# Third attention of a two-layer decoder: four of sixteen copies of turned probabilities, and the first mask addition, given to VectorE

## The edit

VectorE adds the mask of group 0, between its scaling of group 0 and of group 1. Of the turned probabilities, VectorE copies out groups 3, 7, 11 and 15, each two places behind the scaling in its loop; ScalarE keeps the other twelve. The loop of VectorE gets one more pass, in which group 15 is copied; the reciprocals of the last tile (`inverse(TT - 1)`) still stand behind the loop.

```diff
@@ gpsimd
-                for g in range(GROUPS):
+                for g in range(1, GROUPS):
                     pool.wait_ge(sem["scaled_ready"], g + 1)
@@ scalar, attention(n)
-                        if n == 2 and g >= 1:
+                        if n == 2 and g % QUADS:
                             evacuate(g - 1)
-                    if n == 2:
-                        evacuate(GROUPS - 1)
@@ vector, attention(n)
+                    def first_mask():
+                        dve.wait_ge(sem["scaled_ready"], 1)
+                        keep = mask_in[:].bitcast(F32)[:, 0:1, :].to_broadcast([P, 4, S])
+                        dve.tensor_tensor(scaled[0], scaled[0], keep, ALU.add).then_inc(sem["masked_ready"], 1)
+
                     def evacuate(g):
                         dve.wait_ge(sem["probsT_ps"], GROUPS * n + g + 1)
@@
-                    for g in range(GROUPS + (1 if n == 2 else 2)):
+                    for g in range(GROUPS + 2):
                         if n == 2:
                             if g < GROUPS:
                                 scale(g)
-                            if g >= 1:
+                            if g == 0:
+                                first_mask()
+                            if 1 <= g <= GROUPS:
                                 maxima(g - 1)
+                            if g >= 2 and (g - 2) % QUADS == QUADS - 1:
+                                evacuate(g - 2)
```

## The computation

```
q = (query @ Wq.T + bq)      # query: layernorm(x); 16 heads of 16
k = (key @ Wk.T + bk)        # key, value: ctx_1024
v = (value @ Wv.T + bv)
scores = einsum('bhqd,bhkd->bhqk', q, k) / sqrt(16)
scores = scores * script_mask[:, None, :, :]
scores = where(mask == 0, -inf, scores)
attn = softmax(scores, axis=-1)
out = einsum('bhqk,bhkd->bhqd', attn, v)
return out.transpose(...).reshape(b, s, h) @ Wo.T + bo
```

## Baseline

| What | Value |
|---|---|
| Median of three runs | 2567.98 us (2563.02 to 2571.92) |
| The profiled execution's own time | 2560.36 us |
| Its span | 2558.6 us |
| TensorE matmul busy | 2254.9 us (88%) |
| VectorE busy | 1772.3 us (69%) |
| ScalarE busy | 1727.5 us (68%) |
| GpSimd busy | 1037.1 us (41%) |
| First turn's third attention, 494 to 552 us: TensorE, VectorE, ScalarE, GpSimd busy | 46.03, 42.19, 47.20, 37.64 us of 58.00 |
| Granted TensorE clock there | 0.86 of full speed |

### One profiled run, no edit

The page is one execution under the profiler, slowest core; times in us unless marked ns, Lnnn a source line. Parts: engine busy times, 40 slices in busy tenths (PEclk is TensorE's granted clock), DMA queues, the critical chain, the costliest instruction groups (busy, mean ns, idle before and its releaser), DMA issues.

```text
span 2558.6 us, 37509 instructions
## 1 busy us (share of the span) xinstructions
PE 2254.9 (88%) x14042; PEld 1283.7 (50%) x14086; DVE 1772.3 (69%) x2350; ACT 1727.5 (68%) x3465; POOL 1037.1 (41%) x577
## 2 busy tenths in 40 slices
PE   4898999989889898988988989898898898989889
PEld 2564545552465454555256545455425554545542
DVE  4687979764467797976356779797535678879753
ACT  2556959568455795946845579695684558778667
POOL 0002838544200393953410049395250005748515
PEclk9999999999999898999999989899999998989999
DMA  7000101004100010100400001010140001101013
GB/s 216 9 1 18 50 18 42 17 9 120 35 10 1 17 50 17 50 9 9 136 18 9 1 26 42 25 42 9 28 118 10 1 1 34 33 26 41 9 43 103
DMA packets 46226, 93.21 MB, mean 36 GB/s; under 512 B 9808, under 2 KB 27856, under 8 KB 46032
## 3 DMA queue, kind: packets, MB, share of 16 engines
q1 hardware_dynamic: 43856, 88.56, 11.3%
q10 hardware_dynamic: 2176, 2.10, 0.2%
HBM read 87.22 MB, written 3.41 MB: 35 GB/s over the span
## 4 chain that ended last, share of the span: by engine, by line
PE 56%; DVE 14%; issue 14%; ACT 8%; POOL 7%; DMA 0%; SPq 0%; POOLq 0%; DVEq 0%; ACTq 0%
PE ps L1650 17%; PE ps L1644 9%; POOL region L523 5%; PE ps L1438 5%; PE ps L1455 4%; PE ps L1349 3%; PE ps L1470 3%; DVE region L941 2%; DVE region L957 2%; ACT region L612 2%; PE ps L1379 2%; DVE region L950 1%; PE ps L1597 1%; POOL region L499 1%; PE ps L1445 1%
## 5 line engine op out<-in xcount | busy, mean ns | idle before, releaser
L1644 PEld LDWEIGHTS ps<-ident,region 128*128 128x128 f32 x1920 | 248.6, 146 | 278.8 <-issue 217.6
L733 ACT ACTIVATE region<-region,small 128x510 f32<-128x510 f32 x512 | 368.0, 719 | 14.8 <-DVE xT L1186 9.2
L467 POOL TENSOR_TENSOR rstd<-var_eps,minus_half 128x2 f32<-128x2 f32 x56 | 44.9, 801 | 767.9 <-DVE var_eps L903 665.8
L741 ACT ACTIVATE region<-region 128x512 f32<-128x512 f32 x480 | 338.1, 707 | 0.3
L1186 DVE TENSOR_TENSOR_SCAN region<-region,ps 128x512 f32<-128x512 f32 x256 | 312.4, 1220 | 21.7 <-ACT region L733 4.0
L1644 PE MATMUL ps<-ident,region 128*128 128x128 f32 x1920 | 296.2, 280 | 31.8 <-ACT region L741 31.8
L509 POOL TENSOR_TENSOR region<-region 128x1024 f32<-128x1024 f32 x128 | 302.7, 2365 | 48.5 <-DVE region L1186 48.5
L612 ACT ACTIVATE region<-ps,region 128x256 f32<-128x256 f32 (+1 forms) x512 | 221.8, 445 | 138.9 <-DVE region L941 121.8
L1455 PE MATMUL ps<-ident,region 128*128 128x128 f32 x1408 | 205.9, 291 | 73.4 <-ACT region L596 24.4
L1650 PE MATMUL ps<-region,ident 128*128 128x512 f32 x512 | 265.1, 605 | 0.0
L523 POOL TENSOR_TENSOR region<-region 128x512 f32<-128x512 f32 x120 | 152.1, 1274 | 222.6 <-DVE region L1282 222.6
(11 more groups left out here) (258 smaller groups left out, 4280.5 us busy)
## 6 DMA issues: line engine op xcount, KB each, us to landing
region<-c_dram SPq DMA_DIRECT2D x64, 512.0 KB, 3.8
region<-gates_dram SPq DMA_DIRECT2D x256, 128.0 KB, 2.8
ctx_in<-in_ctx SPq DMA_DIRECT2D x8, 256.0 KB, 3.4
x_in<-in_x SPq DMA_DIRECT2D x8, 256.0 KB, 3.0
w_in<-in_inT SPq DMA_DIRECT2D x2, 1024.0 KB, 10.0
mask_in<-in_mask SPq DMA_DIRECT2D x8, 256.0 KB, 3.0
side<-in_side SPq DMA_DIRECT2D x8, 256.0 KB, 2.8
out<-x ACTq DMA_DIRECT2D x8, 256.0 KB, 2.3
```

Of the source, the lines that this page charges most:

```text
L733: actv.activation(dA[:, p % 2, :].rearrange("p (g t) -> p g t", g=PAIR)[:, :, 1:], delta[:, m, :].rearrange("p (g t) -> p g t", g=PAIR)[:, ...
L741: actv.activation(buT[n % 2][:, tt, :], duT[:, tt, :], ACT.Copy, scale=bT[:, tt, n:n + 1])\
L1644: ins = pe.transpose(ps[:, BU_BANK + q % 4, of(0, tt)], buT[n % 2][:, tt, m * P:(m + 1) * P], ident[:])
```

## Timing with the edit

Run time went up by 1.8%.

| | us |
|---|---|
| Before, median | 2568.22 (2563.02 to 2571.92) |
| After, median | 2609.76 (2607.59 to 2623.73) |
| Ratio | 1.018, 95% interval 1.0156 to 1.0204 |
| Profiled executions, span before and after | 2558.6 and 2610.1 |

The change costs 41.5 us by the medians and 51.5 us between the two executions that were profiled (the one of before was among its fastest). The direction was forecast, the size was not: 22 us, at most 33, were forecast. What follows takes the profiled pair apart.

The account below looks back on a forecast made before the run. The third attention was taken as a ring of in-order engines waiting on each other; delays of 6.3 us a turn, 25 us over four turns, less slack, gave 22 us likeliest and 2590 us predicted, range 2575 to 2601.

Parts of the forecast that it names:

- where VectorE's copies of groups 3, 7 and 11 stand in its program: Third attention: VectorE waits for group 3's transposes until 514.39, copies until 515.6, then scales group 6 2.2 us late.
- VectorE's added busy time: Third attention: VectorE gains four copies of 1.22 us a turn; the forecast counted their place as what matters.
- The first mask brings nothing: Start of third attention: VectorE's own addition, about 1.2 us, replaces a 1.33 us wait for GpSimd; reduction starts at 497.9 as before.
- ScalarE's four copies of 1.0 us fewer: Third attention: some of ScalarE's 1.0 us per copy comes back only where no such wait stands ahead.
- The sum of the delays: Third attention: 2.2, 2.5 and 0.9 us for groups 3, 7, 11, plus 0.7: 6.3 us a turn, 25 over four.
- the last copy: End of third attention: VectorE takes 1.22 us against ScalarE's 1.02, with the last reciprocals made behind it; about 0.7 us.
- slack: Third attention: stretches of low TensorE clock with VectorE idle take up part of the 25 us, leaving 22 us likeliest.
- The rival: Third attention: VectorE catches up, ScalarE, freed of 4 x 1.0 us a turn, sets the period; 2560 us; faster by over 0.3%: 0.07.

## Looking back

### Why the prediction had the direction right and the size wrong

**The main cause of the 41.5 us: where VectorE's copies of groups 3, 7 and 11 stand in its program.** The change puts each behind the reduction of the next group and ahead of the scaling two groups on. At that point TensorE hadn't made the transposes. At group 3 VectorE stood still for 3.12 us, copied for 1.22 us, and the scaling, the mask, the reduction and ScalarE's exponentials came after; ScalarE waited 4.12 us at 517.36 us, where it had waited 0.34 us. With these three copies one pass later in VectorE's program, and nothing else altered, the kernel took 2571.6 us instead of 2609.8, against 2566.9 us of the kernel before beside it. A small copy next to each of them took 0.29 us there and 1.27 us in the changed kernel, so up to about 1 us at each place is not the wait's. The prediction had VectorE stand at this place until the transposes were made and everything behind it come later; that step held.

**That VectorE's added busy time is not the main cause** was implied, and the runs bear it out. With all copies back on ScalarE and an addition of 2.4 us on VectorE at each place, which waits for nothing, the kernel took 2574.7 us against 2568.1.

**The first mask brings nothing.** The prediction said so, because VectorE had stood idle for GpSimd's mask there. This held: with the first mask alone on VectorE the kernel took 2571.5 us against 2568.1, a ratio of 1.0009 with 1 inside its interval, and with the copies alone 2615.7 us.

**That ScalarE's four copies of 1.0 us fewer bring nothing back** where such a wait stands ahead was borne out. Its busy time in the stage fell from 48.2 to 44.5 us, and the stage grew by 10.5 us in the first turn.

**The sum of the delays was too small, and this is most of the miss.** The prediction added up 2.2, 2.5 and 0.9 us for the copies of groups 3, 7 and 11 and 0.7 us for the last copy, ahead of the last reciprocals: 6.3 us a turn, 25 us in all. The first turn's marks give, before and after:

| Stretch | before | after | more | forecast |
|---|---|---|---|---|
| first scaling to scaling of group 6 | 19.22 | 21.22 | 2.00 | 2.2 |
| to scaling of group 10 | 12.44 | 16.43 | 3.99 | 2.5 |
| to scaling of group 14 | 14.00 | 16.75 | 2.75 | 0.9 |
| to the last multiplication | 16.29 | 18.04 | 1.75 | 0.7 |
| sum | 61.95 | 72.44 | 10.49 | 6.3 |

The first stretch was right to 0.2 us. From the second on the forecast gave 2.5 and 0.9 us as estimates without a working, and neither held a price for a slower TensorE. With VectorE only waiting at those places, and every copy back on ScalarE, the second stretch took 13.45 us, 1.0 more than before. The copy in series added 1.14 us, and TensorE's transposes, value products and scores ahead of it took 5.01 us instead of 3.13. Wait, copy and slower TensorE, 1.0, 1.14 and 1.88 us, together come to the 3.99 us of that stretch. The last stretch was under-reckoned too: with the last copy alone on VectorE the kernel lost 7.2 us, 1.8 us a turn, not 0.7.

**The step that failed outright** was that slack would take up a part of the delays, because TensorE's clock was low in stretches and VectorE idle there, and bring 25 us down to 22. It went the other way: 41.5 us were lost, more than the 25 without any slack. The idle time that the delays made for TensorE was followed by more low clock. The windows of the changed kernel's first turn:

```profile
515.00:521.00 6.00, 3.65 (x53) 2.90 (x54) 5.97 (x8) 2.98 (x9) 3.35 (x2) 1.00 0.00 0
521.00:528.00 7.00, 6.35 (x56) 4.51 (x53) 4.74 (x5) 6.76 (x22) 6.07 (x3) 0.53 0.00 0
528.00:538.00 10.00, 7.52 (x85) 5.60 (x82) 7.68 (x8) 4.63 (x17) 3.92 (x2) 0.99 0.01 2
538.00:545.00 7.00, 5.81 (x52) 4.18 (x54) 4.15 (x4) 6.85 (x24) 5.48 (x3) 0.54 0.01 4
```

TensorE was busy for 3.65 of 6.00 us at 2.4 GHz, then the clock stood near 1.2 GHz for 7 us, just when the work that VectorE and ScalarE had held up arrived; and so again 17 us later. Before, the clock stayed at full speed from 521 to 533 us:

```profile
521.00:533.00 12.00, 9.86 (x126) 7.58 (x126) 10.51 (x10) 11.26 (x37) 9.00 (x4) 1.00 0.01 1
```

The stage's clock fell from 0.86 in every turn to 0.79 in the first and 0.70 in the others, and the stage lost 10.5 us in the first turn and 12.6 to 13.5 us in the others. The Trainium skill, "TensorE: Matmul & The Clock Gate", section "What's actually happening", says that "the default state is throttled, and activity releases the throttle"; the trace agrees, with 0.53 granted behind a stretch in which TensorE was busy for 3.65 of 6.00 us. Read so, idle time that VectorE made for TensorE cost something again in the steps behind it.

The clock's share was read from traces and not isolated by a run: no kernel here held the clock up while the copies stood in the wrong place. Two turns of one kernel, that with the added VectorE work, give an idea of its size: the same instructions took 62.2 us in one turn at 0.89 and 66.4 us in another at 0.79. With VectorE only waiting, the clock stayed at 0.87 and the kernel lost 7.3 us, so the wait without the copy did not bring the clock down. Why the later turns of the changed kernel fell lower than its first is open.

**The rival**, that VectorE catches up and ScalarE's freed time shortens the stage, to 2560 us, didn't come about at the place the change chose. Nor did it with the copies one pass later, where the kernel took 2571.6 us against 2566.9: no kernel here was faster than the one before.

### What to carry to other kernels

When work is moved to a less busy engine, first ask what it waits for at that place in the engine's program, and what stands behind it: an in-order engine that waits for a late input holds up everything it would have produced meanwhile, and four copies cost 41.5 us in one place and 4.7 us with three of them one pass later. Put the copy behind the instruction that others wait for, at a point where the trace shows its input ready. If the delay opens gaps on TensorE, add the price of its low clock to the sum, not slack.

### What the runs showed of the hardware

A small VectorE copy within SBUF takes 0.29 us alone and up to 1.29 us while GpSimd works. The source view gives it in ns as min/median/max, first in the kernel before, where one ran from 515.95 to 517.24 us and GpSimd's addition from 514.71 to 517.09 us, then with the copies one pass later, where one started at 518.41 us, just after GpSimd's addition had ended at 518.39 us:

```profile
L963 DVE COPY xn<-region x48: 293/294/1286, 69.1 to 2445.7; 128x256 f32<-128x256 f32 x48
L966 DVE COPY xn<-region x48: 293/294/296, 68.5 to 2459.6; 128x256 f32<-128x256 f32 x48
```

In the kernel with VectorE's added additions, an addition of two SBUF operands behaved likewise: 1.22 us with GpSimd idle, 2.49 us from 511.78 us, when GpSimd's own addition ran from 510.81 to 513.18 us. It ended 1.1 us after GpSimd did, about its own length. The scaling, which reads one operand from PSUM, took at most 1.226 us throughout, and VectorE's copy out of PSUM at most 1.226 us. The Trainium skill, "SBUF — State Buffer", section "Who interferes with whom", says that VectorE and GpSimd share a port pair, that a VectorE instruction with two SBUF inputs contends there with a GpSimd instruction that reads SBUF, and that a VectorE copy in a two-port mode contends with GpSimd too, where the one that issues first holds the pair for its whole instruction. The trace agrees, with 2.49 against 1.22 us for the addition and 1.29 against 0.29 us for the copy, though no view here shows in which mode the copy ran.
